# A graph layer's edge pipeline: the second layer with its weights resident, turned afterwards, and sixteen picked tiles in a body

### What does this kernel compute?

```python
m_in = jnp.concatenate([x[src], x[dst], edge_attr], axis=-1)
h = jax.nn.silu(m_in @ W1 + b1)
messages = jax.nn.silu(h @ W2 + b2)
agg = jax.ops.segment_sum(messages, dst, num_segments=x.shape[0])
node_in = jnp.concatenate([x, agg], axis=-1)
update = jax.nn.silu(node_in @ W3 + b3)
out = layernorm(x + update)
```

### Which lines change?

- Twelve picked tiles in a body become sixteen.
- The second layer was four matmuls with `h` as the loaded operand and the weights streamed, which gave messages with edges on partitions. Now it is one matmul with the block-diagonal weights loaded and 512 columns of `h` streamed, features on partitions, and its result goes to the bank that also holds the first layer's result (`z1_ps`).
- ScalarE adds the bias `b2` in the silu that reads this result, and writes SBUF. The VectorE pass that added the bias is gone. Four TensorE transposes then turn the messages into `z2_ps`, after the first layer of the next group.
- The first layer of the next group now waits until the messages of this one have left the shared bank.
- `masked` and `kept` are laid out so that the sums that follow read them in order; the passes that write them write with a stride.
- Two waits are placed anew: the second round of picking waits for the rows of the pick before, and reading a lot of finished sums waits for a later step.

```diff
@@ -74,7 +74,7 @@
-    PER_BODY = 12
+    PER_BODY = 16
     PICKED = T - 1
     PARTS = 2
     HB = C // H
@@ -156,6 +156,7 @@
         w2_bd = sb("w2_bd", [P, P])
         w3a = sb("w3a", [P, H])
         b1_col = sb("b1_col", [P, 1])
+        b2_col = sb("b2_col", [P, 1])
         b2_rep = sb("b2_rep", [P, H])
         base_bc = sb("base_bc", [P, Q * P])
         base_i = sb("base_i", [1, Q * P], I32)
@@ -180,7 +181,7 @@
         find = sb("find", [P, 2])
         key_diag = sb("key_diag", [P, P])
         hot_place = [sb("hot_place0", [P, 2, HB]), sb("hot_place1", [P, 2, HB], I32)]
-        kept = sb("kept", [P, HB, H])
+        kept = sb("kept", [P, H, HB])
         rows_T = sb("rows_T", [P, 2, SETS, P], F32R)
         dst_rel = sb("dst_rel", [P, 2, T])
@@ -188,7 +189,7 @@
         h_T = sb("h_T", [P, C])
         msg = sb("msg", [P, HT, 2, H])
         beyond = sb("beyond", [P, 4, T])
-        masked = sb("masked", [P, C])
+        masked = sb("masked", [P, H, T])
         every = sb("every", [P, H])
         pair = sb("pair", [P, 2, 2, H])
@@ -573,8 +575,8 @@
                 nc.scalar.activation(h_T[:, :], z1_ps[:, :], ACT.Silu, bias=b1_col[:, :]).then_inc(s_h, 1)
             def second_silu(k, v):
-                act.wait_ge(s_biased, done(k, v))
-                nc.scalar.activation(z2_ps[:, :], z2_ps[:, :], ACT.Silu, bias=zero_col[:, :]).then_inc(s_msg, 1)
+                act.wait_ge(s_z2, done(k, v))
+                nc.scalar.activation(msg_all, z1_ps[:, :], ACT.Silu, bias=b2_col[:, :]).then_inc(s_msgT, 1)
             act.wait_ge(s_flag, 1)
             general = act.value_load(flags_i[0:1, 0:1], min_val=0, max_val=1)
@@ -598,7 +600,7 @@
                     place_ea(k, u + LEAD, tail=isinstance(k, int) and k * B + u + LEAD == FULL)
                 second_silu(k, u)
                 if with_lot and u == LOT_READ:
-                    act.wait_ge(s_added, k * B + SETTLED)
+                    act.wait_ge(s_added, k * B + LOT_READ)
                     read_lot(k - 1, k - 1)
                 if with_lot and u == LOT_SILU:
                     update(lots, k - 1, LT)
@@ -756,14 +758,8 @@
                                             z2_ps[:, :].rearrange("p (k f) -> p k f", f=H),
                                             b2_rep[:, :].unsqueeze(1).to_broadcast([P, T, H]))
-            def add_bias(k, v):
-
-
-                dve.wait_ge(s_z2, done(k, v))
-                z2 = z2_ps[:, :].rearrange("p (k f) -> p k f", f=H)
-                nc.vector.tensor_add(z2, z2, b2_rep[:, :].unsqueeze(1).to_broadcast([P, T, H])).then_inc(s_biased, 1)
-
             def pair_messages(k, v, tail=False):
+
                 dve.wait_ge(s_msg, done(k, v))
                 if tail:
@@ -774,12 +770,12 @@
                     dve.wait_ge(s_cut, 1)
                 nc.vector.tensor_reduce(every[:, :], z2_ps[:, :].rearrange("p (k f) -> p f k", f=H),
                                         AX.X, ALU.add).then_inc(s_every, 1)
-                nc.vector.tensor_mul(masked[:, :].rearrange("p (c a f) -> p c a f", a=2, f=H),
+                nc.vector.tensor_mul(masked[:, :, :].rearrange("p f (c a) -> p c a f", a=2),
                                      z2_ps[:, :].rearrange("p (c a f) -> p c a f", a=2, f=H),
                                      beyond[:, v % 4, :].rearrange("p (a c) -> p c a", a=2).unsqueeze(3).to_broadcast([P, HT, 2, H])
                                      ).then_inc(s_masked, 1)
                 dve.wait_ge(s_masked, done(k, v))
-                nc.vector.tensor_reduce(pair[:, v % 2, 1, :], masked[:, :].rearrange("p (k f) -> p f k", f=H),
+                nc.vector.tensor_reduce(pair[:, v % 2, 1, :], masked[:, :, :],
                                         AX.X, ALU.add).then_inc(s_other, 1)
                 dve.wait_ge(s_every, done(k, v))
                 dve.wait_ge(s_other, done(k, v))
@@ -819,17 +815,18 @@
                 dve.wait_ge(s_round, n * ROUNDS + (r + 1))
                 rows = pick_ps[r][:, :].rearrange("p (k f) -> p k f", f=H)
                 hot = hot_place[r][:, i % 2, :].unsqueeze(2).to_broadcast([P, HB, H])
+                kept_rows = kept[:, :, :].rearrange("p f k -> p k f")
                 if r == 0:
-                    nc.vector.tensor_mul(kept[:, :, :], rows, hot).then_inc(s_picked, 1)
+                    nc.vector.tensor_mul(kept_rows, rows, hot).then_inc(s_picked, 1)
                 else:
                     dve.wait_ge(s_picked, n * ROUNDS + 1)
                     dve.nop(nofuse=True)
-                    nc.vector.copy_predicated(kept[:, :, :], hot, rows).then_inc(s_picked, 1)
+                    nc.vector.copy_predicated(kept_rows, hot, rows).then_inc(s_picked, 1)
             def place_rows(k, i):
                 n = k * PER_BODY + i
                 dve.wait_ge(s_picked, n * ROUNDS + ROUNDS)
-                nc.vector.tensor_reduce(edge_in[:, TARGET[i] % S, PICKED, XS], kept[:, :, :].rearrange("p k f -> p f k"),
+                nc.vector.tensor_reduce(edge_in[:, TARGET[i] % S, PICKED, XS], kept[:, :, :],
                                         AX.X, ALU.add).then_inc(s_row, 1)
             def beside(k, u, place):
@@ -889,7 +886,8 @@
                     add_messages(k, u - 1)
                 if with_picks:
                     beside(k, u, AFTER_SUMS)
-                add_bias(k, u)
+                if first and u == 0:
+                    dve.wait_ge(s_oh, LEAD - 1)
                 at = u + LEAD
                 if not (isinstance(k, int) and k * B + at > FULL):
                     prepare(k, at, tail=isinstance(k, int) and k * B + at == FULL)
@@ -1038,6 +1035,9 @@
             def first_layer(k, v):
                 pe.wait_ge(s_win[v % NW], k * (16 * (B // NW)) + 16 * (v // NW + 1))
                 pe.wait_ge(s_in_c, done(k, v))
+                if not (isinstance(k, int) and k * B + v == 0):
+
+                    pe.wait_ge(s_msgT, done(k, v - 1))
                 nc.tensor.matmul(z1_ps[0:H, :], w_in[:, v % NW, :], in_T[:, 0, :], start=True, stop=True)
                 nc.tensor.matmul(z1_ps[H:P, :], w_in[:, v % NW, :], in_T[:, 1, :], start=True, stop=True).then_inc(s_z1, 1)
@@ -1051,7 +1051,14 @@
             def second_layer(k, v):
                 pe.wait_ge(s_h, done(k, v))
-                by_edges().then_inc(s_z2, 1)
+                nc.tensor.matmul(z1_ps[:, :], w2_bd[:, :], h_T[:, :], start=True, stop=True).then_inc(s_z2, 1)
+
+            def turn_messages(k, v):
+
+                pe.wait_ge(s_msgT, done(k, v))
+                for c in range(HT):
+                    last = nc.tensor.transpose(z2_ps[:, c * P:(c + 1) * P], msg_all[:, c * P:(c + 1) * P], ident[:, :])
+                last.then_inc(s_msg, 1)
             def sum_messages(k, v, tail=False):
@@ -1077,6 +1084,9 @@
                 b = min(NT, a + HB)
                 if piece == 0:
                     pe.wait_ge(s_rowsT, n + 1)
+                if (r, c) == (1, 0) and not (isinstance(k, int) and n == 0):
+
+                    pe.wait_ge(s_picked, n * ROUNDS)
                 done_with = (r, c + 1) not in PIECES
                 for j in range(PARTS):
                     last = nc.tensor.matmul(pick_ps[r][:, 0:(b - a) * H], rows_T[:, i % 2, c, :],
@@ -1115,6 +1125,7 @@
                     pe.wait_ge(lots.read, k)
                     update(lots, k - 1, LT, lot_T)
                 first_layer(k, u + 1)
+                turn_messages(k, u)
                 if with_picks:
                     beside(k, u, AFTER_FIRST)
@@ -1137,6 +1148,7 @@
                     step(BODIES, u, with_picks=False)
                 sum_messages(0, FULL - 1)
                 second_layer(0, FULL)
+                turn_messages(0, FULL)
                 sum_messages(0, FULL, tail=True)
                 pe.wait_ge(lots.summed, LOTS)
                 with pe.If(late == 1):
```

More of the change, by code:

```diff
@@ L246, in gnn_layer @@
         s_z2 = sem("z2_done")
-        s_biased = sem("z2_biased")
-        s_msg = sem("messages_done")
+        s_msgT = sem("messages_done")
+        s_msg = sem("messages_turned")
         s_cut = sem("tail_cut")
@@ L310, in gnn_layer @@
         ea_t = edge_attr[FULL * G:E, :].rearrange("(p t) d -> p (t d)", t=TT)
-        n_weights = 2 * NW + 1 + 4 + 2 + 2 + 2 + 1 + 1
+        n_weights = 2 * NW + 1 + 2 * 6 + 1 + 1
         BANKS = [(k, min(k + HT, NT)) for k in range(0, NT, HT)]
@@ L542, in _ @@
                 loads += [(w_node[half, a, 0, :], W1[H:2 * H, :]), (w_node[half, a, 1, :], W3[0:H, :]),
-                          (w3a[half, :], W3[H:2 * H, :]), (w2_bd[half, half], W2), (b1_col[half, :], column(b1))]
+                          (w3a[half, :], W3[H:2 * H, :]), (w2_bd[half, half], W2), (b1_col[half, :], column(b1)),
+                          (b2_col[half, :], column(b2))]
             loads += [(b2_rep[:, :], row(b2).to_broadcast([P, H])), (b_node[:, 1, :], row(b3).to_broadcast([P, H]))]
@@ L934, in _ @@
                 add_messages(0, FULL - 1)
-                add_bias(0, FULL)
```

### Where does the old version spend its time?

One profiled execution on the slowest core, in us unless ns is written; L12 is line 12 of the kernel. 1 busy time (PEld: TensorE's weight loads), 2 busy tenths in 40 slices (PEclk: granted clock), 3 DMA queues, 4 the chain that ended last, 5 costly groups with the idle time before them and its releaser, 6 DMA issues.

```text
span 3711.1 us, 51553 instructions
## 1 busy us (share of the span) xinstructions
PE 2967.3 (80%) x15108; PEld 2096.2 (56%) x15108; DVE 2569.2 (69%) x5725; ACT 1081.3 (29%) x1687; POOL 2781.1 (75%) x2943
## 2 busy tenths in 40 slices
PE   3898878888788788887888888887877787878885
PEld 2666555565555555555555555555555555555553
DVE  7788767667676666666667676766766667666674
ACT  1333323223232322323223232232323223232232
POOL 7777777777777777777777777777777777777774
PEclk9999888888898989888888888989889898888886
DMA  7121121212122221222211212121122211222111
GB/s 168 36 46 35 37 46 37 39 35 47 35 37 39 35 47 35 37 39 41 42 35 37 46 37 39 35 47 35 37 39 36 46 35 37 39 41 42 34 31 26
DMA packets 328736, 154.48 MB, mean 42 GB/s; under 512 B 215582, under 2 KB 281151, under 8 KB 328470
## 3 DMA queue, kind: packets, MB, share of 16 engines
q0 software_dynamic: 93856, 96.30, 14.7%
q1 hardware_dynamic: 232774, 54.48, 7.0%
q10 hardware_dynamic: 1840, 0.34, 0.1%
HBM read 141.26 MB, written 9.62 MB: 41 GB/s over the span
## 4 chain that ended last, share of the span: by engine, by line
POOL 74%; issue 24%; PE 1%; POOLq 1%; DMA 0%; DVE 0%; ACT 0%; ACTq 0%; DVEq 0%
POOL edge_in L489 74%; DMA edge_in<-in_x_dram,src_i 0%; PE in_ps L1023 0%; POOLq L508 0%; PE pick_ps L1082 0%; PE z_ps L1047 0%; POOLq L509 0%; PE upd_ps L1101 0%; DVE pair L782 0%; DMA src_i<-in_src_dram 0%; PE agg_ps L1060 0%; DVE z_ps L764 0%; DVE every L775 0%; ACT z_ps L577 0%; PE z_ps L1041 0%
## 5 line engine op out<-in xcount | busy, mean ns | idle before, releaser
L489 POOL DMA_INDIRECT edge_in<-in_x_dram,src_i x2933 | 2779.9, 948 | 895.5 <-issue 892.0
L1082 PE MATMUL pick_ps<-parts,rows_T 128*128 128x512 f32 (+1 forms) x4992 | 1575.7, 446 | 0.0
L1082 PEld LDWEIGHTS pick_ps<-parts,rows_T 128*128 128x128 f32 x4992 | 957.2, 211 | 483.6 <-issue 311.6
L1023 PE MATMUL in_ps<-ident,edge_in 128*128 128x128 f32 x3128 | 502.2, 313 | 597.0 <-DMA edge_in<-in_x_dram,src_i 596.9
L1023 PEld LDWEIGHTS in_ps<-ident,edge_in 128*128 128x128 f32 x3128 | 404.1, 161 | 696.2 <-issue 529.9
L569 ACT COPY in_T<-in_ps 128x1024 f32<-128x1024 f32 x391 | 396.1, 1013 | 1169.3 <-PE in_ps L1023 1116.2
L577 ACT ACTIVATE z_ps<-z_ps,zero_col 128x512 f32<-128x512 f32 x391 | 258.8, 662 | 1175.3 <-DVE z_ps L764 1175.3
L764 DVE TENSOR_TENSOR z_ps<-z_ps,b_rep 128x512 f32<-128x512 f32 x391 | 271.8, 695 | 457.8 <-PE z_ps L1047 457.3
L1047 PEld LDWEIGHTS z_ps<-w_bd,h_T 128*128 128x128 f32 x3128 | 490.9, 231 | 29.3
L1047 PE MATMUL z_ps<-w_bd,h_T 128*128 128x128 f32 x3128 | 492.4, 310 | 0.0
L1041 PE MATMUL z_ps<-in_T,w_in 128*64 128x512 f32 x782 | 423.7, 624 | 1.2 <-ACT in_T L569 1.2
(11 more groups left out here) (101 smaller groups left out, 1538.4 us busy)
## 6 DMA issues: line engine op xcount, KB each, us to landing
edge_in<-in_x_dram,src_i POOLq DMA_INDIRECT x2933, 2.5
ea<-in_edge_attr_dram SPq DMA_DIRECT2D x48, 512.0 KB
w_in<-node_terms SPq DMA_DIRECT2D x391, 12.0 KB
node_terms<-h_T SPq DMA_DIRECT2D x12, 256.0 KB, 2.5
node_terms<-lot_T SPq DMA_DIRECT2D x12, 256.0 KB, 2.4
y<-in_x_dram SPq DMA_DIRECT2D x15, 192.0 KB, 5.1
term<-node_terms SPq DMA_DIRECT2D x15, 192.0 KB
out_dram<-y SPq DMA_DIRECT2D x15, 192.0 KB, 2.3
```

The costliest lines, as they stand in the source:

```text
L489: pool.indirect_dma_start(out=edge_in[:, to_slot, t, XS], out_offset=None, in_=x[:, :], in_offset=bass.IndirectOffsetOnAxis(ap=indices[:, ...
L1023: last = nc.tensor.transpose(in_ps[:, t // HT, t % HT * P:(t % HT + 1) * P], edge_in[:, s, t, :], ident[:, :])
L1082: last = nc.tensor.matmul(pick_ps[r][:, 0:(b - a) * H], rows_T[:, i % 2, c, :], parts[:, j, a:b, :].rearrange("p k f -> p (k f)"), start=( ...
```

### How long did it take before?

| quantity | value |
|---|---|
| median of the timed runs | 3711.44 us |
| the profiled execution's own time, and its span | 3712.98 us, 3711.1 us |
| TensorE busy; weight loads busy | 2967.3 us (80%); 2096.2 us (56%) |
| VectorE busy | 2569.2 us (69%) |
| ScalarE busy | 1081.3 us (29%) |
| GpSimd busy | 2781.1 us (75%) |
| mean granted TensorE clock | 0.885 |
| matmuls of the picked rows | 4992, 1575.7 us busy |
| second layer by chunks of 128 edges | 3128 instructions, 492.4 us busy |
| VectorE: bias of the second layer | 391, 271.8 us busy, 695 ns each |
| VectorE: sum of the masked messages | 391, 400.5 us busy, 1024 ns each |
| VectorE: sum of all messages | 391, 266.1 us busy, 681 ns each |

### What was expected?

GpSimd's row gathers were taken to set the pace, with TensorE and VectorE staying below it. 3711 - 80 = 3631 us, with a few us for a longer tail, gave 3635 us, 8 times in 10 between 3624 and 3690.

### Faster or slower?

New time over old: 1.0656, so slower.

| | before | after |
|---|---|---|
| median of the timed runs | 3711.18 us (3710.01 to 3713.55) | 3955.1 us (3952.32 to 3957.68) |
| ratio after / before, 95% interval | | 1.0656 [1.0644, 1.0668] |
| span of the profiled execution | 3711.1 us | 3953.9 us |
| VectorE busy | 2569.2 us | 3041.3 us |
| TensorE busy | 2967.3 us | 3271.8 us |

The kernel became 6.6% slower.

A forecast was written before the change was run, and what follows sets the result against it.

The forecast's parts named there:

- The gathers: GpSimd's row gathers set the pace; four fewer in each of 16 bodies, 64 x 1.252 us = 80 us off.
- TensorE's step without the slow copy: TensorE's own pace after the change: about 8.75 us a step plus some tenths for waits, narrowly below 9.18 us.
- some tenths for waits: Added to TensorE's step for waits on the picked rows and on the pair sums, which start only after the turning.
- 7.09 + 1.1 + 0.5: TensorE's step in us: one early step of the old trace, 4.3 more pick matmuls, four transposes; second layer adds nothing.
- The bound of 9.18 us: Average step the gathers allow afterwards, 176 / 24 x 1.252 us; other engines count only if slower than the gathers.
- the late start: TensorE starts some 100 us late; named beside its step staying narrowly below 9.18 us.
- VectorE's work: VectorE's step loses 0.70 us of bias and perhaps 0.3 us of masked sum, gains about 0.7 us: some 6 us.
- From VectorE's length to the time: VectorE counts only if it becomes slower than the gathers' 9.18 us a step; forecast at some 6 us.
- The way to the slower side: More waits and lower-clock spells bring TensorE's step to 9.4 us, about 3775 us; slower by over 0.2%: 0.08.

The follow-up runs named there:

- run 12: Not a follow-up run: words of "the gathers may run 12 groups ahead", where a slot holds a whole group; no time belongs to it.

### Why was the prediction wrong?

The measured time is 3955.1 us, 6.6% above before; forecast were 3635 us, faster, with 0.08 for slower. The main cause is the predicated copy that writes `kept` with a stride of 32 bytes: 2346 ns against 726 ns, once for each of 256 picks. It holds VectorE back, VectorE's pair sums come late, and TensorE stands for them. With this copy alone writing in order, and everything else of the change in place, the kernel took 3633.4 us (that kernel leaves the second round of picked rows out of its sum). With the layouts of both `kept` and `masked` put back it took 3632.8 us.

**The gathers: right.** The forecast had 64 gathers fewer at 1.252 us each, 80 us, and so 3631 us where GpSimd sets the pace. GpSimd made 2869 gathers of 946 ns in the kernel after, but stood 277.5 us for slots that TensorE had not emptied. With both layouts put back it stood 7.3 us and the time was 3632.8 us.

**TensorE's step without the slow copy: near in the sum, off in the parts.** From the early part of the trace, where TensorE worked off its backlog, the forecast built about 8.75 us of work for the new step, plus some tenths for waits, against 9.18 us that the gathers allow. Its terms, 7.09 + 1.1 + 0.5, add up to 8.7. With both layouts put back the steps had a mean of 8.97 us, so the total was good. But TensorE was busy for only 3152.5 / 391 = 8.06 us of it, and stood 332.6 / 391 = 0.85 us for the pair sums. Part of that wait was already in the 7.09 us, as this row of the same step in the trace before shows:

```profile
113.29 0.32 PE L1060 MATMUL agg_ps<-edge_in,pair 128*64 128x48 f32 x4 [0.58 <-DVE pair L786]
```

Without it the forecast's work is 8.1 us, close to the 8.06 measured. A wait of the old kernel had been taken over as work, and that it fitted the new kernel, where the sums stand elsewhere in the step, is in part luck. In the changed kernel the wait was 592.4 / 391 = 1.52 us a step, where the forecast had some tenths, and the mean step was 9.80 us.

**The bound of 9.18 us: too wide.** A slot holds a whole group, so the gathers may run 12 groups ahead. They start at 4 us and TensorE's transposes at 99 us, and this backlog of 95 us has to be worked off as well. As an estimate, 95 us over 390 steps is 0.24 us a step, so a kernel that is to end with its gathers needs about 8.94 us and not 9.18. The forecast named the late start, but did not put it into the bound. With `kept` alone put back the mean step was 9.04 us, and the last group was transposed 30 us after the last gather started; the kernel took 3659.1 us. With both layouts put back it was 3 us, and 3632.8 us (the 8.97 us hold waits for rows from the time when the backlog was gone).

**VectorE's work: the step that failed.** It had "VectorE loses the bias pass (0.70 us in a step) and perhaps 0.3 us of the masked sum, and gains about 0.7 us of picks, so it remains at some 6 us". Measured were 3041.3 / 391 = 7.8 us for a step, against 2569.2 / 391 = 6.6 us before and 2608.7 / 391 = 6.7 us with both layouts put back. The change turned two layouts round. The forecast counted what one of the readers gains and gave the writers their old lengths. The table has the length of each pass with the side that changed, the write of a multiply or a copy and the read of a sum, in order and with a stride:

| pass of VectorE, 128x512 | in order | with a stride |
|---|---|---|
| multiply into `masked` | 680 ns | 1089 ns |
| sum of `masked` | 686 ns | 1024 ns |
| multiply into `kept` | 683 ns | 1120 ns |
| predicated copy into `kept` | 726 ns | 2346 ns |
| sum of `kept` | 686 ns | 1034 ns |

A sum gains about 0.34 us and a multiply loses 0.41 to 0.44 us, so even `masked`, with one write and one read, is a loss of 0.07 us a step; putting it back as well, after `kept`, took the time from 3659.1 to 3632.8 us. `kept` is written twice and read once, and loses 0.44 + 1.62 - 0.35 = 1.7 us for each pick. The Trainium skill, Advanced Engine Details and Errata, section SBUF Cachelines, says that SBUF has lines of 16 bytes, that accesses need at least two hits on a line for full performance, and that a different line for each access is penalised. A stride of 32 bytes touches a new line with every element, and the traces agree for all three writing passes (1.6, 1.6 and 3.2 times the length). That the predicated copy lengthens so much more than the multiplies is measured here, 728 against 2346 ns with nothing but the layout of `kept` changed; why is left open.

**From VectorE's length to the time: a link the forecast weighed too lightly.** It judged VectorE by a mean for a step, which at 7.8 us is still under 9.18. But the pair sums now begin only after the turning, and TensorE has little else before it needs them, so a late VectorE stops it. In the changed kernel a step with a copy in it took a median of 10.60 us, without one 8.65 us. TensorE stood 592.4 us for the pair sums (71.7 us before), 405.5 us with `kept` put back, and 332.6 us with both. The same chain was there before the second layer was turned: the old kernel with sixteen picks took 3666.4 us, and with the strided `kept` besides 4078.0 us, so the turned layer is not what makes the copy dear.

Of the 322 us between the changed kernel and the one with both layouts put back, 260 us are this wait (592.4 against 332.6 us). Another 119 us are TensorE's own work, the same 16,118 matmuls which took longer (busy 3271.8 against 3152.5 us) at a mean granted clock of 0.955 instead of 0.988, and 53 us of waits for gathered rows go the other way. A long stop costs a second time: after one of 2.33 us the clock was 0.71 and 0.72 in two windows of 3 us.

**The way to the slower side: right in form, too small and without the cause.** It named TensorE's step going to 9.4 us by more waits and by spells at the lower granted clock, and gave slower 0.08. The step went to 9.80 us, by waits for VectorE above all. The mean clock rose against the kernel before, from 0.885 to 0.955, but stayed under the 0.988 of the kernel with both layouts put back. No term of the forecast had VectorE become slower.

**Why sixteen picks matter.** The changed kernel with twelve picks took 3712.3 us, as the kernel before (ratio 1.0006), although its copy took 2343 ns too: TensorE then stood 490.8 us for gathered rows, and 174.5 us for the pair sums: the delay went into the slack that the rows left. The gain of the picks and the harm of the layout use the same slack. Each pick more takes 1.252 us from the gathers, so that TensorE has less time for a step (9.18 us in place of 9.39), and gives VectorE one more slow copy.

**What each part was worth, in this order.** Picks alone, in the old kernel: 3710.0 to 3666.4 us. With the new second layer and both old layouts: 3632.8 us, so the second layer, with the bias moved to ScalarE, brought 34 us more. The layout of `masked` costs 26 us when added to these, that of `kept` a further 296 us. Other orders were run only in part (the strided `kept` on the old second layer cost 412 us), so these are no fixed prices.

### What carries over to other kernels?

- A layout that makes a reader go in order makes its writer go with a stride. Price both ends, each times how often it runs, and the predicated copy apart from the others.
- Where one engine sets the pace, the others' losses are hidden up to the slack, and a change that lowers the pace uses that slack up. Compare the new pace with the whole step of the other engines, their waits for each other in it (9.80 us here), and not with a mean of busy time (7.8 us). If such an engine starts behind, it has to be faster than the pace by the backlog as well.
- A step that is read off a trace may hold a wait. Take the wait out before adding work, and price it by itself.

### What did the runs show of the hardware?

- A strided write is not charged alike: 128x512 float32 written to SBUF at a stride of 32 bytes took 1.6 times as long as in order for a multiply (687 to 1120 ns) and 3.2 times for a predicated copy (728 to 2346 ns).
- A sum over 512 float32 a partition took 686 ns in order and 1024 to 1069 ns at a stride of 256 bytes in SBUF. The sum of all messages, with that same stride but from PSUM, took 687 ns, as short as the one in order.
- The mean granted clock of TensorE did not follow its busy share alone. It was 0.885 before, 0.933 in the changed kernel with twelve picks and 0.909 in the old kernel with sixteen picks and the strided `kept`, with TensorE busy for 80% of the span in all three; it was 0.955 at 83% in the changed kernel and 0.988 at 87% with both layouts put back. It was low behind stops: before, a 3.29 us stop at 1209 us of the trace was followed by windows of 3 us at 0.81 and 0.62, and in the changed kernel a 2.33 us stop by two at 0.71 and 0.72.
